# Second attention of a two-layer kernel: context products on 64 rows per head, and another order of the steps

## The diff under test

The context tile has no zero rows any more. Each head of a pair is multiplied on its own 64 rows, rows 0 to 63 into one PSUM bank and rows 64 to 127 into another, alternating. `b_pc` is two banks; the scores and the transposed probabilities share one; the transposed inputs lie in the free middle of the two banks. The split inputs and the transposed probabilities have two buffers. Every engine's step is put in a new order, and the output projection and the context products each come one step later.

```diff
@@ load, memory
-                sp.dma_start(ctx_z[hp * SEQ:(hp + 1) * SEQ, slot, hp, :, :], ctx_keys[t]).then_inc(z_in[slot], 16)
+                sp.dma_start(ctx_k[hp * SEQ:(hp + 1) * SEQ, slot, :, :], ctx_keys[t]).then_inc(z_in[slot], 16)
-        probT = sb("c_probT", [P, CH // 2, P])
+        probT = sb("c_probT", [P, 2, CH // 2, P])
-        b_q, b_k, b_s, b_pT, b_pc, b_out = (ps("c_b_" + n) for n in ("q", "k", "s", "pT", "pc", "out"))
+        b_q, b_k, b_sp, b_out = (ps("c_b_" + n) for n in ("q", "k", "sp", "out"))
+        b_pc = ps("c_b_pc", (P, 2 * BANK))
+        half = CH // 2 * P
+        b_s, b_pT = b_sp[:, 0:half], b_sp[:, half:2 * half]
+        pc_heads = [b_pc[:, 0:half], b_pc[:, 3 * half:4 * half]]
+        b_in = b_pc[:, half:half + KD * P + P]
@@ PE
-                have(pe, s["norm_done"], 2 * ch.n)
+                have(pe, s["norm_done"], 2 * ch.n - 1)
                 for m, (a, b) in enumerate(SPLITS):
...
                 mm.then_inc(s["qk_done"], 1)
+                have(pe, s["norm_done"], 2 * ch.n)
                 m = 0
@@ PE, scores
                 have(pe, s["sub_done"], ch.n)
+                have(pe, s["pT_used"], ch.n)
@@ PE, weigh_context
+                if ch.c == CHUNKS - 2 and before(ch.t, T - 2):
+                    have(pe, s["xT_whole"], ch.t + 3)
                 have(pe, s["pT_used"], ch.n + 1)
                 have(pe, s["pc_split"], ch.n)
-                for hp in range(2):
-                    for b in range(2):
-                        out = b_pc[:, :].rearrange("p (i e b q) -> p i e b q", i=CH // 2, e=2, b=2)[:, :, hp, b, :]
-                        mm = pe.matmul(out, ctx_z[:, slot, hp, b, :], probT[:, :, b * SEQ:(b + 1) * SEQ], start=True, stop=True)
+                for b in range(2):
+                    for hp in range(2):
+                        rows, seq = slice(hp * SEQ, (hp + 1) * SEQ), slice(b * SEQ, (b + 1) * SEQ)
+                        out = pc_heads[hp].rearrange("p (i b q) -> p i b q", i=CH // 2, b=2)[:, :, b, :]
+                        mm = pe.matmul(out, ctx_k[rows, slot, b, :], probT[rows, ch.c % 2, :, seq], start=True, stop=True)
@@ PE, order of a step
-                if ch.back(2).real:
-                    transpose_heads(ch.back(2))
                 if ch.real:
-                    project(ch)
-                if ch.back(4).real:
-                    project_output(ch.back(4))
+                    project(ch, slot)
+                if ch.c == CHUNKS - 2 and before(ch.t, T - 1):
+                    transpose_inputs(ch.t + 1, 1 - slot)
+                if ch.back(5).real:
+                    project_output(ch.back(5))
                 if ch.back(3).real:
                     transpose_probs(ch.back(3))
-                if ch.c == CHUNKS - 2 and before(ch.t, T - 1):
-                    transpose_inputs(ch.t + 1, 1 - slot)
+                if ch.back(4).real:
+                    weigh_context(ch.back(4), 1 - slot)
+                if ch.back(1).real:
+                    transpose_heads(ch.back(1))
                 if ch.back(2).real:
                     scores(ch.back(2))
-                if ch.back(3).real:
-                    weigh_context(ch.back(3), slot if ch.c >= 3 else 1 - slot)
@@ ScalarE, order of a step
-                if ch.back(4).real:
-                    high_contexts(ch.back(4))
+                if ch.real:
+                    squares(ch, 1, b_k)
                 if ch.back(3).real:
                     exponent(ch.back(3))
                 if ch.back(2).real:
                     copy_heads(ch.back(2), 1)
                 if ch.real:
-                    squares(ch)
+                    squares(ch, 0, b_q)
+                if ch.c == CHUNKS - 2 and before(ch.t, T - 1):
+                    whole_inputs(ch.t + 1)
                 if ch.back(2).real:
                     copy_heads(ch.back(2), 0)
                 if ch.real:
                     inverse_norms(ch)
                 if ch.back(3).real:
                     copy_probs(ch.back(3))
+                if ch.back(4).real:
+                    high_contexts(ch.back(4))
                 if ch.c == CHUNKS - 2 and before(ch.t, T - 1):
-                    whole_inputs(ch.t + 1)
-                if ch.c == CHUNKS - 1 and before(ch.t, T - 1):
-                    high_inputs(ch.t + 1)
+                    high_inputs(ch.t + 1, 1 - slot)
                 if ch.real:
                     high_keys(ch)
@@ VectorE, order of a step
+                if ch.back(3).real:
+                    shift_scores(ch.back(3))
+                if ch.back(6).real and ch.back(6).c == CHUNKS - 1:
+                    add_residual(ch.back(6).t)
+                if ch.real:
+                    sum_squares(ch, 1)
+                if ch.back(3).real:
+                    sum_probs(ch.back(3))
+                if ch.real:
+                    sum_squares(ch, 0)
+                    normalise_heads(ch)
                 if ch.back(4).real:
                     low_contexts(ch.back(4))
-                if ch.back(3).real:
-                    sum_probs(ch.back(3))
-                if ch.back(5).real and ch.back(5).c == CHUNKS - 1:
-                    add_residual(ch.back(5).t)
-                if ch.real:
-                    sum_squares(ch)
-                    normalise_heads(ch)
-                if ch.back(2).real:
-                    shift_scores(ch.back(2))
                 if ch.c == 1 and before(ch.t, T - 1) and not is_first(ch.t):
                     normalise(dve, ch.t + 1, 1 - slot)
@@ GpSimd, order of a step
+                if ch.back(1).real:
+                    high_queries(ch.back(1))
+                    low_keys(ch.back(1))
                 if ch.back(3).real:
                     divide(ch.back(3))
-                if ch.c == CHUNKS - 1 and before(ch.t, T - 1):
-                    low_inputs(ch.t + 1)
-                if ch.real:
-                    split_heads(ch)
+                if ch.back(1).real:
+                    low_queries(ch.back(1))
+                if ch.c == CHUNKS - 2 and before(ch.t, T - 1):
+                    low_inputs(ch.t + 1, 1 - slot)
```

More of the change, by code:

```diff
@@ L991, in attention1 @@
         names = ("g_in", "g_set", "id16_set", "wq_high", "wq_split", "wk_high", "wk_split",
-                 "vT_done", "vT_used", "m_done", "m_high", "m_split", "rstd_done", "zeroed", "xln_done", "xT_done", "pc_done")
+                 "vT_done", "vT_used", "m_done", "m_high", "m_split", "rstd_done", "xln_done", "xT_done", "pc_done")
         s = {n: sem("c_" + n) for n in names}
@@ L997, in attention1 @@
         ctx_tok = sb("c_ctx", [P, 2, CD])
-        ctx_z = sb("c_ctx_z", [P, 2, 2, 2, CD])
+        ctx_k = sb("c_ctx_k", [P, 2, 2, CD])
         xln = sb("c_xln", [P, 2, D])
@@ L1029, in _ @@
                 sp.dma_start(gk_row[:, :], io["L1_xattn_gk"].partition_broadcast(P)).then_inc(s["g_in"], 16)
-                sp.wait_ge(s["zeroed"], 1)
                 load_context(sp, 0, 0)
@@ L1088, in _ @@
             def _(pool):
-                pool.memset(ctx_z[:, :, :, :, :].bitcast(U32), 0).then_inc(s["zeroed"], 1)
                 pool.wait_ge(shared["attention1_in"], 16 * 4)
@@ L1098, in attention1 @@
         xT_f = sb("c_xT_f", [P, KD * P + P])
-        xT = [sb(f"c_xT{i}", [P, KD * P + P], F32R) for i in range(2)]
+        xT = [sb(f"c_xT{i}", [P, 2, KD * P + P], F32R) for i in range(2)]
         sq = sb("c_sq", [P, 2, CH * HD1])
@@ L1123, in attention1 @@
         NCH = CHUNKS * T
-        TAIL = 5
+        TAIL = 6
         SCALE = 1.0 / np.sqrt(HD1)
@@ L1153, in steps, with both_heads_of_pair @@
                 body(Chunk(T, c), T % 2)
+        def both_heads_of_pair(tile):
+            return tile[:, :, :].rearrange("p (i e) n -> p e i n", e=2)
+        pc_both = b_pc[:, :].rearrange("p (g r) -> p g r", g=4)[:, 0:4:3, :].rearrange("p e (i n) -> p e i n", i=CH // 2)
         @block.sync
@@ L1173, in transpose_inputs, with project @@
                 have(pe, s["xln_done"], t + 1)
-                have(pe, s["t_used"], 2 * (CHUNKS * (t - 1) + 1))
+                have(pe, s["pc_split"], CHUNKS * (t - 1) - 2)
                 for k in range(KD):
-                    pe.transpose(b_t[0][:, k * P:(k + 1) * P], xln[:, slot, k * P:(k + 1) * P], ident[:, :])
-                pe.transpose(b_t[0][:, KD * P:KD * P + P], ctx_tok[:, slot, :], ident[:, :]).then_inc(s["xT_done"], 1)
-            def project(ch):
+                    pe.transpose(b_in[:, k * P:(k + 1) * P], xln[:, slot, k * P:(k + 1) * P], ident[:, :])
+                pe.transpose(b_in[:, KD * P:KD * P + P], ctx_tok[:, slot, :], ident[:, :]).then_inc(s["xT_done"], 1)
+            def project(ch, slot):
                 if ch.c == 0:
                     have(pe, s["xT_split"], ch.t + 1)
+                cols = slice(ch.c * BANK, (ch.c + 1) * BANK)
+                have(pe, s["norm_done"], 2 * ch.n - 1)
+                for m, (a, b) in enumerate(SPLITS):
```

(73 more changed lines are left out.)

## What the kernel has to compute

```python
q = rmsnorm((hidden_states @ Wq).reshape(B, Sq, H, D), gq)
k = rmsnorm((encoder_hidden_states @ Wk).reshape(B, Skv, H, D), gk)
v = (encoder_hidden_states @ Wv).reshape(B, Skv, H, D)
scores = jnp.einsum('bqhd,bkhd->bhqk', q, k) * scale
attn = jax.nn.softmax(scores, axis=-1)
out = jnp.einsum('bhqk,bkhd->bqhd', attn, v).reshape(B, Sq, H * D)
return out @ Wo
```

## Baseline

| what | value |
|---|---|
| time, median of 3 (lowest to highest) | 1997.13 us (1996.82 to 2000.54) |
| span of the profiled execution | 1996.9 us |
| exponents of the third stage (one per step) from 1000 to 1600 us | 91, so 6.59 us per step |
| normalisation of one tile (L1010, VectorE, once per 4 steps) | 642 ns |
| copy of one tile's transposed inputs (L1270, ScalarE, once per 4 steps) | 479 ns |
| PE matmul busy over the whole span | 1730.3 us (87%) |
| ScalarE, VectorE, GpSimd busy over the whole span | 1178.8, 1347.3, 913.8 us |

### One profiled run, no edit

One profiled execution on the slowest core, in us unless ns is written; L12 is line 12 of the kernel. 1 busy time (PEld: TensorE's weight loads), 2 busy tenths in 40 slices (PEclk: granted clock), 3 DMA queues, 4 the chain that ended last, 5 costly groups with the idle time before them and its releaser, 6 DMA issues. The chain is left out here.

```text
span 1996.9 us, 49472 instructions
## 1 busy us (share of the span) xinstructions
PE 1730.3 (87%) x17248; PEld 1428.5 (72%) x17249; DVE 1347.3 (67%) x3073; ACT 1178.8 (59%) x2181; POOL 913.8 (46%) x870
## 2 busy tenths in 40 slices
PE   4788888878999995899999999999999996888880
PEld 3666666655888885788888888888888883674540
DVE  5999999956344445688787888778787873752222
ACT  3777777743232223688888888888888873322220
POOL 2677767723000001566666666666666650251116
PEclk8899999978999998899999999999999998999995
DMA  5000000013000002200000000000000003022215
GB/s 155 7 6 5 5 7 5 3 48 126 1 0 0 0 0 74 70 10 4 8 8 8 8 8 8 8 8 5 7 8 8 9 5 120 21 71 64 71 61 171
DMA packets 62571, 60.31 MB, mean 30 GB/s; under 512 B 11088, under 2 KB 58320, under 8 KB 61872
## 3 DMA queue, kind: packets, MB, share of 16 engines
q1 hardware_dynamic: 57568, 46.03, 7.5%
q0 software_dynamic: 4944, 13.51, 2.0%
HBM read 40.90 MB, written 18.61 MB: 30 GB/s over the span
## 5 line engine op out<-in xcount | busy, mean ns | idle before, releaser
L1417 POOL TENSOR_TENSOR c_qk_p<-c_qk,c_zero 128x512 f16<-128x512 f32 x128 | 133.1, 1040 | 269.9 <-PE c_b_t L1203 146.3
L1298 ACT COPY c_qkT<-c_b_t 128x1024 f16<-128x1024 f16 x256 | 255.6, 999 | 0.0
L1347 DVE TENSOR_REDUCE c_ssq<-c_sq 128x4 f32<-128x512 f32 x256 | 173.5, 684 | 86.0 <-ACT c_sq L1281 82.4
L1241 PEld LDWEIGHTS c_b_out<-c_wm,c_pc 128*128 128x128 f32 x1536 | 198.0, 188 | 19.5 <-DVE c_pc L1376 5.8
L1241 PE MATMUL c_b_out<-c_wm,c_pc 128*128 128x256 f32 x1536 | 203.7, 282 | 5.1 <-DVE c_pc L1376 3.3
L1190 PE MATMUL c_b_q<-c_wq,c_xT 128*128 128x512 f32 x768 | 202.3, 400 | 0.0
L1354 DVE SCALAR_TENSOR_TENSOR c_qk<-c_b_k,c_inv,c_gain 128x128 f32<-128x128 f32 x512 | 144.1, 344 | 83.1 <-ACT c_inv L1288 83.1
L1190 PEld LDWEIGHTS c_b_q<-c_wq,c_xT 128*128 128x128 f32 x768 | 147.3, 192 | 34.8
L1232 PE MATMUL c_b_pc<-c_probT,c_ctx_z 128*128 128x128 f32 x1024 | 147.7, 288 | 9.1 <-issue 5.1
L841 ACT ACTIVATE b_sg<-b_gate 128x512 f32<-128x512 f32 x64 | 38.3, 598 | 192.0 <-PE b_gate L779 191.8
L1419 POOL TENSOR_TENSOR c_qk_p<-c_qk,c_qk_p 128x512 f16<-128x512 f32 x128 | 151.1, 1181 | 0.0
(11 more groups left out here) (288 smaller groups left out, 4509.8 us busy)
## 6 DMA issues: line engine op xcount, KB each, us to landing
d_row_in<-expert_rows_in SPq DMA_DIRECT2D x39, 128.0 KB, 2.0
expert_rows_out<-d_y POOLq DMA_DIRECT2D x39, 128.0 KB, 2.0
x_sb<-in_x SPq DMA_DIRECT2D x4, 1024.0 KB, 8.8
c_ctx_z<-in_ctx SPq DMA_DIRECT2D x64, 64.0 KB, 2.3
out<-x_sb SPq DMA_DIRECT2D x8, 512.0 KB, 3.2
expert_rows_in<-d_zeros SPq DMA_DIRECT2D x1, 2560.0 KB, 17.1
expert_rows_in<-d_zeros SPq DMA_DIRECT2D x1, 2432.0 KB, 10.7
a_ctx<-in_ctx SPq DMA_DIRECT2D x32, 64.0 KB, 1.8
```

Source lines behind the costliest of these rows:

```text
L1241: mm = pe.matmul(b_out[:, 0:D], pc[a][:, h, :], wm[b][:, ch.c * CH + h, :], start=(ch.c == 0 and h == 0 and m == 0), stop=(ch.c == CHUNKS ...
L1298: act.copy(qkT[:, i, :, :, :].rearrange("p a h n -> p (a h n)"), b_t[i][:, :].bitcast(F16)).then_inc(s["t_used"], 1)
L1347: dve.tensor_reduce(ssq[:, i * CH:(i + 1) * CH], sq[:, i, :].rearrange("p (h d) -> p h d", d=HD1), AX.X, ALU.add).then_inc(s["ssq_done"], 1)
L1417: pool.tensor_tensor(high[:, 0], qk[:, 0, :], zero[:, :].broadcast_to([P, CH * HD1]), ALU.add).then_inc(s["q_high"], 1)
```

## Measured

The edit cost 0.92% of the run time.

The changed kernel takes 2016.88 us (median of 4, 2014.39 to 2023.1), the kernel before in the same comparison 1998.49 us. The ratio is 1.0092, with a 95% interval of 1.008 to 1.0104: slower by 18.4 us.

The account below looks back on a forecast made before the run. The prediction took a VectorE and ScalarE loop without PE as the bound: 6.42 us plus 0.25 per step, partly overlapped to 6.64, so 128 times 0.05 us, 7 us more, giving 2004 us, 8 times in 10 between 1953 and 2020.

Parts of the forecast that it names:

- PE would no longer bind: In the changed stage, PE, which set the step of 6.59 us, would need about 6.05 us and the other engines would not follow.
- The products would halve, 0.54 us off PE's step: PE's eight context products, 1.16 us per step, would run two beside each other, a gain of 0.54 us in 128 steps.
- PE would idle some 9%: With the step taken as 6.64 us, PE would stand idle for some 9%.
- A loop through VectorE and ScalarE of 6.42 us: Squares of queries, key normalisation, score maximum, exponent, next squares: 1.97, 1.64, 0.60, 1.00 and 1.21 us, without PE.
- About 1.0 us more per tile: Input normalisation (0.64 us) and input copy (0.48 us) enter the loop: 0.25 us per step, 6.67 us at worst, 6.64 taken.
- The other side: VectorE and ScalarE overlap more, PE stays the bound: 1935 us, or 1965 at half; faster by over 0.2% had chance 0.38.

## Looking back

### Why the prediction was right, and where its sizes were off

The main cause: the change took 0.34 us per step from the matmul engine (PE) and at the same time put VectorE's instructions in an order that lets a loop of dependences, in which the matmul engine has no part, set the step. The narrower context products alone, in the old orders, made the kernel faster, 1979.2 us against 2000.3. The new orders took that back and 18 us more, to 2016.9 us. Moving one instruction of VectorE, the low part of the contexts, from ahead of the maximum of the scores to behind their shift brought it to 1995.1 us, and two more moves on VectorE that shorten the next loop to 1977.7 us.

The forecast of 2004 us had the direction and this loop. It had 7 of the 18 us, and some of its agreement is luck, as said at each step.

- *PE would no longer bind.* Right. PE was busy for 594 of 600 us before and 570 after, and with the zero padding put back in the new order the kernel took 2021.5 us against 2016.9, with overlapping intervals.
- *The products would halve, 0.54 us off PE's step.* Too large: they held PE for 0.99 us before and 0.65 us after, so 0.34 us. The forecast halved their listed 1.16 us (half of which is 0.58 and not 0.54), and not the 0.99 us from their start to that of PE's next group. It stayed without effect on the sum, as PE was not what the step was summed from. That PE would idle some 9% was too much as well: it was 5%. The smaller saving accounts for about half of that (a need of 6.25 us in a step of 6.69 is 7% idle); the rest is not explained.
- *A loop through VectorE and ScalarE of 6.42 us, summed from distances between starts in the trace before.* Right: the same loop measured 6.43 us from exponent to exponent in a plain step after. That it fits within 0.01 us is in part luck: from the squares of the queries to the normalisation of the keys it was 2.06 us and not 1.97, and from the maximum of the scores to the exponent 0.91 us and not 1.00.
- *About 1.0 us more per tile, from the input normalisation and the copy of the inputs, partly hidden.* Too small, and only in part the right cause. The two steps of a tile that hold them lasted 0.78 and 0.47 us longer than a plain one, 1.24 us in all, and nothing of it was hidden: the mean step was 6.69 us where the sum took 6.64 and called 6.67 the worst. This term was mis-sized: 128 times 0.05 us, 7 us, against 14.0 us measured over 127 steps. And the first of the two steps also holds an earlier tile's residual, which VectorE adds and which the forecast did not count. With the normalisation moved to another step it still lasted 6.82 us, so only 0.38 of its 0.78 us went with the normalisation.
- *The drain of the pipeline, at the end of the stage.* Left out. The profile has 3.9 us more outside the exponents. From the last exponent to the last residual it has 12.3 us against 7.5: 2.3 to 2.8 us for the added step of depth, as the other kernels with the new orders show, and some 2 us in which the granted clock was 0.50 in this execution. With 14.0 us in place of 7, and the 3.9 us, the forecast of 2004 us becomes 2015 us, the span of the profile.
- *Another loop right behind.* The prediction took the loop for the only one. With it shortened the step fell to 6.50 us and not to PE's own time: a second loop of 6.44 us, from the projection of the keys over their squares and sum, the sum of the probabilities, the division, PE's transposes, products and scores back to the next projection, stood beside it. That is why a move which took 0.6 us out of the first loop gave 0.19 us per step, and why the normalisation moved into a gap gave 9 to 11 us and not 20.
- *The other side, that the engines overlap more and the step falls to 6.1 us.* It did not happen with this change. With both loops shortened single steps of 6.1 and 6.15 us appeared, but the mean was 6.38 us.

### What to carry to other kernels

When an engine is busy for 99% of a stage, look for the longest loop through the other engines before work is taken from it, and in the new order, not the old: here the new order's loop was 6.42 us against 6.58 us of the whole step before, and what comes once per tile lifted it above. Such a loop can be summed before the kernel is built, from distances between starts (not from durations) of the instructions of the old trace, put in the new order: 6.42 us summed, 6.43 measured. In a program with a fixed order on each engine, put what nobody waits for soon behind the instruction that the next engine waits for (here 22 us). Work that comes once in several steps fits into a gap only if the gap of that very step is free: in the step with the residual the input normalisation gained nothing there (2022.2 us against 2016.9), one step earlier 9 to 11 us.

### What the runs showed of the hardware

- Two fp32 matmul groups on 64 rows each, alternating between the two row halves and two PSUM banks, took 0.65 us for eight matmuls of 64x128 by 128 columns, against 0.99 us for the eight on 128 rows into one bank: 1.5 times and not twice as fast. Against eight on 128 rows in the same order and banks (0.89 us) it is 1.4 times.
- In the profile a single matmul of either kind lasts about as long (median 272 ns on 64 rows, 276 ns on 128), so the gain cannot be seen in the mean duration of one; it is in the distance to the next group's start.
- The squares of the keys started 1.07 us after the start of their three matmuls, although these are listed with 0.95 us. Distances between starts held such gaps, where sums of durations would not have.
- As the stage ran empty in the changed kernel, the granted clock went from 1.00 (1655 to 1668 us, PE busy for 8.6 of 13 us) to 0.76 (1668 to 1671 us) and 0.50, the lower of the two levels, 1.2 GHz (1671 to 1677 us). The same output projection of 12 matmuls, listed with 1.70 us at 1.00, was listed with 2.93 us at 0.50. In the traces of the five other kernels with the new orders it kept 1.67 to 1.70 us there.
